# Row maxima transposed in f32 and split behind PSUM, with key products and queries around the shift's wait

**Trace summary.** How to read it: one execution, slowest core, us unless ns; L and a number is a source line. 1 busy time by engine, 2 the same in 40 slices (tenths; PEclk the granted TensorE clock), 3 DMA queues, 4 the chain that set the end, 5 groups by cost and what they waited for, 6 DMA issues and landing times.

```text
span 376.4 us, 5683 instructions
## 1 busy us (share of the span) xinstructions
PE 302.5 (80%) x1791; PEld 248.1 (66%) x1792; DVE 186.5 (50%) x600; ACT 149.7 (40%) x309; POOL 168.5 (45%) x188
## 2 busy tenths in 40 slices
PE   2687979998999999731979999999999990376594
PEld 2455758777777888631458888888888880175473
DVE  4875574573553202458524333333333432978844
ACT  4324424553334335112044444544454450477321
POOL 6650196254213204015646666666666541724700
PEclk9989996996997559755699999999999997598658
DMA  7900005106003000000011111111111205300012
GB/s 210 332 1 2 0 0 169 57 2 195 3 1 85 0 0 21 8 28 0 10 42 37 48 44 42 40 44 42 42 42 42 44 21 165 75 0 0 1 30 84
DMA packets 20933, 18.86 MB, mean 50 GB/s; under 512 B 2179, under 2 KB 17283, under 8 KB 20912
## 3 DMA queue, kind: packets, MB, share of 16 engines
q1 hardware_dynamic: 18416, 13.48, 12.0%
q0 software_dynamic: 2496, 5.12, 5.1%
HBM read 13.94 MB, written 4.65 MB: 49 GB/s over the span
## 4 chain that ended last, share of the span: by engine, by line
PE 66%; DVE 16%; issue 7%; ACT 4%; DMA 3%; POOL 3%; SPq 0%; DVEq 0%; ACTq 0%; POOLq 0%
PE ps_T L1513 9%; PE ps_acc L1297 8%; PE ps_acc L1522 6%; PE ps_B L1282 3%; PE ps_A L1197 3%; PE ps_A L1198 3%; PE ps_A L1199 3%; DVE sb_negmax L828 3%; PE ps_B L1197 3%; PE ps_B L1199 3%; PE ps_B L1198 3%; PE ps_A L1256 2%; PE ps_B L1283 2%; PE ps_B L1284 2%; PE ps_T L1579 2%
## 5 line engine op out<-in xcount | busy, mean ns | idle before, releaser
L1085 DVE TENSOR_TENSOR sb_work<-sb_work,ps_B 128x512 f32<-128x512 f32 x39 | 26.8, 688 | 72.0 <-PE ps_B L1199 54.7
L491 POOL DMA_INDIRECT expert_rows<-sb_work,sb_didx x39 | 38.4, 984 | 37.9 <-DVE sb_work L1092 37.9
L1297 PEld LDWEIGHTS ps_acc<-sb_vblk,sb_probs 124*128 124x128 f32 (+1 forms) x320 | 46.5, 219 | 3.3 <-ACT sb_probs L578 1.5
L578 ACT ACTIVATE sb_probs<-ps_B 124x512 f32<-124x512 f32 (+1 forms) x40 | 23.9, 597 | 57.3 <-PE ps_B L1284 57.3
L1297 PE MATMUL ps_acc<-sb_vblk,sb_probs 124*128 124x27 f32 (+1 forms) x320 | 44.8, 285 | 1.2 <-DVE sb_O L886 1.2
L484 POOL DMA_INDIRECT sb_work<-normed_rows,sb_gidx x39 | 38.1, 976 | 15.7 <-issue 11.3
L674 ACT ACTIVATE sb_TF<-ps_acc 128x512 f32<-128x512 f32 x39 | 23.3, 598 | 49.3 <-PE ps_acc L1522 49.3
L1513 PE MATMUL ps_T<-sb_down_w,sb_TF 128*128 x312 | 41.4, 276 | 0.6 <-DVE sb_work L1092 0.6
L1513 PEld LDWEIGHTS ps_T<-sb_down_w,sb_TF 128*128 128x128 f32 x312 | 37.9, 192 | 4.4 <-issue 1.0
L828 DVE TENSOR_REDUCE sb_negmax<-ps_A 128x4 f32<-128x308 f32 x64 | 28.1, 472 | 22.6 <-PE ps_A L1257 22.6
L400 POOL TENSOR_SCALAR sb_offset<-sb_mv 128x4 f32<-128x4 f32 x12 | 2.9, 240 | 66.7 <-DVE sb_mv L760 66.6
(11 more groups left out here) (263 smaller groups left out, 660.4 us busy)
## 6 DMA issues: line engine op xcount, KB each, us to landing
sb_work<-in_w_gate SPq DMA_DIRECT2D x8, 256.0 KB, 5.9
sb_work<-in_w_up SPq DMA_DIRECT2D x8, 256.0 KB, 2.9
sb_down_w<-in_w_down SPq DMA_DIRECT2D x8, 256.0 KB, 4.2
sb_work<-expert_rows SPq DMA_DIRECT2D x8, 256.0 KB, 4.7
sb_X<-in_x SPq DMA_DIRECT2D x4, 256.0 KB, 6.1
normed_rows<-sb_XN SPq DMA_DIRECT2D x4, 256.0 KB, 3.2
out<-sb_X SPq DMA_DIRECT2D x4, 256.0 KB, 2.3
sb_work<-normed_rows,sb_gidx POOLq DMA_INDIRECT x39, 2.5
```

The lines of the kernel that those rows point to most:

```text
L491: pool.indirect_dma_start(out=expert_d, out_offset=bass.IndirectOffsetOnAxis(ap=didx[:, s:s + 1], axis=0), in_=Y[:, n, :], in_offset=None) ...
L578: act.activation(probs[0:rows_of(c), n % 3, :], ringB[n % 2][0:rows_of(c), :], ACT.Exp, scale=DK ** -0.5).then_inc(exp_done, 1)
L1085: dve.tensor_tensor(HH[:, u, :], SG[:, u, :], ringB[u][:, :], ALU.mult).then_inc(h_done, 1)
L1297: ins = pe.matmul(accs[t // 2][:, a:a + 3 * OC], probs[0:m, n % 3, t * P:(t + 1) * P], vblk[0:m, b, c, :], start=(c == 0 and t % 2 == 0), ...
```

**Timings so far.**

- profiled execution, its own time: 378.18 us
- its span: 376.4 us
- TensorE matmul busy: 302.5 us (80%)
- VectorE busy: 186.5 us (50%)
- ScalarE busy: 149.7 us (40%)
- GpSimd busy: 168.5 us (45%)
- share of the chain that ended last: TensorE, VectorE: 66%, 16%

**Reference program.**

```python
scores = jnp.einsum('bhqd,bhkd->bhqk', qh, kh) / np.sqrt(DK).astype(np.float32)
keep = (padding_mask[:, None, None, :] != 0) & (attn_mask[None, None, :, :] != 0)
scores = jnp.where(keep, scores, -jnp.inf)
probs = jax.nn.softmax(scores, axis=-1)
ctx = jnp.einsum('bhqk,bhkd->bhqd', probs, vh)
```

**Patch.** The shift is no longer split into two bf16 parts on VectorE ahead of its transposes. TensorE transposes the f32 maxima; ScalarE copies the result to bf16 rows 0 to 15 of Z, and VectorE writes the remainder to rows 32 to 47. The mask's 77 key rows move to rows 64 to 127 and 48 to 60, and the rows of the selector with them, so the mask, padding and selector come in ten transfers where there were three, behind two memsets. The pair products are cut into key products and the mask product; in the first batch, key products of two chunks stand ahead of the transposes and the next batch's queries behind them. VectorE's release of the context is given in two halves. Two turns of x lie at other chunks.

```diff
+KEY_ROWS = ((P // 2, 0, P // 2), (LO + H, P // 2, SK - P // 2))
+SHIFT_ROWS = ((0, 96, H), (LO, 96 + H, H))
+ZERO_ROWS = ((H, SK, LO - H), (LO + H + SK - P // 2, SK + LO - H, 96 - SK - LO + H))
...
+X_AT, NORM_AT = {(0, 7): 2, (1, 2): 3}, {(0, 5): 2, (0, 9): 3}
...
-            sp_eng.dma_start(maskt, mask_t).then_inc(mask_in, 16)
-            sp_eng.dma_start(padi[:, :], pad_t).then_inc(mask_in, 16)
-            sp_eng.dma_start(sel[:, :], select).then_inc(sel_in, 16)
+            sp_eng.wait_ge(ones_done, 2)
+            for to, at, m in KEY_ROWS:
+                sp_eng.dma_start(maskt[to:to + m], mask_t[at:at + m]).then_inc(mask_in, 16)
+                sp_eng.dma_start(padi[to:to + m, :], pad_t[at:at + m]).then_inc(mask_in, 16)
+            for to, at, m in (*KEY_ROWS, *SHIFT_ROWS, *ZERO_ROWS):
+                sp_eng.dma_start(sel[to:to + m, :], select[at:at + m]).then_inc(sel_in, 16)
...
-            pool.memset(Z[64:P, :, :], 0.0).then_inc(ones_done, 1)
+            pool.memset(maskt[0:P // 2].bitcast(F32), 1.0).then_inc(ones_done, 1)
+            pool.wait_ge(ones_done, 1)
+            pool.memset(padi[0:P // 2, :].bitcast(F32), 1.0).then_inc(ones_done, 1)
...
-                act.activation(Z[96:96 + 2 * H, b, :], T1[0:2 * H, 0:S // 2].bitcast(BF16), ACT.Copy).then_inc(t1_freed, 1)
+                act.activation(Z[0:H, b, :], T1[0:H, :], ACT.Copy).then_inc(shift_high, 1)
...
-            def shift_out(b):
-                dve.wait_ge(a_freed, a_job("max", b, UNITS - 1) + 1)
-                if b >= 1:
-                    dve.wait_ge(t1_filled, t1("shift", b - 1) + 1)
-                then(dve.tensor_copy(shift[:, :, 0:H], negmax[:, :, :]))
-                dve.tensor_tensor(shift[:, :, H:2 * H], negmax[:, :, :], shift[:, :, 0:H], ALU.subtract).then_inc(shift_done, 1)
+            def shift_low(b):
+
+                dve.wait_ge(shift_high, b + 1)
+                dve.tensor_tensor(Z[LO:LO + H, b, :], T1[0:H, :], Z[0:H, b, :], ALU.subtract).then_inc(t1_freed, 1)
...
-                ins.then_inc(o_done, 1)
+                    if t % 2 == 1:
+                        ins.then_inc((o_first, o_done)[t // 2], 1)
...
-                        if c == 7:
-                            shift_out(b + 1)
+                        if c == 8:
+                            shift_low(b + 1)
...
-                pe.wait_ge(shift_done, b + 1)
+                pe.wait_ge(a_freed, a_job("max", b, UNITS - 1) + 1)
                 for t in range(TB):
-                    ins = pe.transpose(T1[0:2 * H, t * P // 2:(t + 1) * P // 2].bitcast(BF16), shift[:, t, :], ident_bf[:, :])
+                    ins = pe.transpose(T1[0:H, t * P:(t + 1) * P], negmax[:, t, :], ident)
                 ins.then_inc(t1_filled, 1)
 
-            def pair_scores(b, c):
+            def pair_keys(b, c):
...
-                pe.matmul(o, sel[:, pair_at(c):pair_at(c) + m], Z[:, b, :], start=False, stop=True,
+
+            def pair_mask(b, c):
+
+                n, m = NC * b + c, rows_of(c)
+                if c == 0:
+                    pe.wait_ge(t1_freed, t1("shift", b) + 1)
+                pe.matmul(ringB[n % 2][0:m, :], sel[:, pair_at(c):pair_at(c) + m], Z[:, b, :], start=False, stop=True,
                           skip_group_check=True).then_inc(b_filled, 1)
...
+            pair_keys(0, 0)
+            pair_keys(0, 1)
             turn_shift(0)
+            queries(1)
             for b in range(B):
                 for c in range(NC):
-                    pair_scores(b, c)
-                    if c == 0 and b + 1 < B:
+                    if (b, c) not in ((0, 0), (0, 1)):
+                        pair_keys(b, c)
+                    pair_mask(b, c)
+                    if c == 0 and 1 <= b < B - 1:
                         queries(b + 1)
```

More of the change, by code:

```diff
@@ L29 @@
 UNITS = TB * H // GH
+LO = 32
+KEY_ROWS = ((P // 2, 0, P // 2), (LO + H, P // 2, SK - P // 2))
+SHIFT_ROWS = ((0, 96, H), (LO, 96 + H, H))
+ZERO_ROWS = ((H, SK, LO - H), (LO + H + SK - P // 2, SK + LO - H, 96 - SK - LO + H))
 NC = 2 * NH
@@ L69, in pair_at @@
     return c // NH * HW + c % NH * CH
-T0_USES = ([("x", 0), ("x", 1), ("v", 1), ("x", 2), ("o", 0), ("x", 3), ("y", 0)]
+T0_USES = ([("x", 0), ("x", 1), ("v", 1), ("x", 2), ("x", 3), ("o", 0), ("y", 0)]
            + [(k, b) for b in (1, 2, 3) for k in ("o", "y")])
@@ L165, in xattn_moe_xattn_lora_kernel @@
         negmax = sb("negmax", [P, TB, H])
-        shift = sb("shift", [P, TB, 2 * H], BF16)
         O = sb("O", [P, TB, D])
@@ L170, in xattn_moe_xattn_lora_kernel @@
         flag2 = sb("flag2", [P, NT])
-        padf = sb("padf", [SK, 2, B])
-        padk = sb("padk", [SK, B], BF16)
-        padi = sb("padi", [SK, B], I32)
+        padf = sb("padf", [P, B])
+        padk = sb("padk", [P, B], BF16)
+        padi = sb("padi", [P, B], I32)
         L = sb("L", [P, NT, E])
@@ L204, in xattn_moe_xattn_lora_kernel @@
                    for t in (O[:, :, :], XN[:, 1, :, :])]
-        maskt = probs[0:SK, 0, :].bitcast(I32)
-        keept = probs[0:SK, 1, 0:S // 2].bitcast(BF16)
-        maskz = probs[0:SK, 2, :]
+        maskt = probs[:, 0, :].bitcast(I32)
+        keept = probs[:, 1, 0:S // 2].bitcast(BF16)
+        maskz = probs[:, 2, :]
         onehot = work[:, 0:2048].bitcast(BF16).rearrange("p (q i) -> p q i", i=P)
@@ L283, in xattn_moe_xattn_lora_kernel @@
         b_filled, exp_done, pv_done = sem("b_filled"), sem("exp_done"), sem("pv_done")
-        v_filled, v_done, o_done = sem("v_filled"), sem("v_done"), sem("o_done")
-        keep_done, pad_done, ones_done, z_done, z_pool, shift_done = (
-            sem(n) for n in ("keep_done", "pad_done", "ones_done", "z_done", "z_pool", "shift_done"))
+        v_filled, v_done, o_first, o_done = (sem(n) for n in ("v_filled", "v_done", "o_first", "o_done"))
+        keep_done, pad_done, ones_done, z_done, z_pool, shift_high = (
+            sem(n) for n in ("keep_done", "pad_done", "ones_done", "z_done", "z_pool", "shift_high"))
         ln_stats, ln_rstd, ln_done = sem("ln_stats"), sem("ln_rstd"), sem("ln_done")
@@ L405, in _ @@
             then(pool.memset(power[:, :], -0.5))
-            pool.memset(Z[64:P, :, :], 0.0).then_inc(ones_done, 1)
+            pool.memset(maskt[0:P // 2].bitcast(F32), 1.0).then_inc(ones_done, 1)
+            pool.wait_ge(ones_done, 1)
+            pool.memset(padi[0:P // 2, :].bitcast(F32), 1.0).then_inc(ones_done, 1)
             for n in range(2):
                 rows_ = slice(P // 2 * (1 - n), P // 2 * (2 - n))
-                pool.wait_ge((ones_done, kb_zero)[n], 1)
+                pool.wait_ge((ones_done, kb_zero)[n], 2 - n)
                 pool.memset(KB[rows_, :, n, :, :].bitcast(F32), 0.0).then_inc(kb_zero, 1)
@@ L431, in _ @@
                     scale_and_offset(1, offset_early)
-                pool.tensor_scalar(Z[0:SK, b, :], maskz, padf[:, 0, b:b + 1], None, ALU.add).then_inc(z_pool, 1)
+                pool.tensor_scalar(Z[:, b, :], maskz, padf[:, b:b + 1], None, ALU.add).then_inc(z_pool, 1)
             for n in range(2):
@@ L622, in _ @@
                         turned("o", b - 1)
[L623 to L626, removed]
+                    if (b, c) in NORM_AT:
+                        norm_early(NORM_AT[b, c], 0)
+                    if (b, c) in X_AT:
+                        turned("x", X_AT[b, c])
                     if b >= 1 and c == 7:
@@ L790, in _ @@
             second_parts(3, early_lo[:, WQD:], raw[:, WQD:], early_hi[:, WQD:])
-            dve.wait_ge(mask_in, 32)
+            dve.wait_ge(ones_done, 2)
+            dve.wait_ge(mask_in, 64)
             dve.tensor_scalar(keept, maskt, 0, None, ALU.not_equal).then_inc(keep_done, 1)
@@ L795, in _ @@
             dve.tensor_scalar(maskz, maskt, 0, HARD, ALU.is_equal, ALU.mult)
-            dve.tensor_scalar(padf[:, 0, :], padi[:, :], 0, HARD, ALU.is_equal, ALU.mult).then_inc(pad_done, 1)
+            dve.tensor_scalar(padf[:, :], padi[:, :], 0, HARD, ALU.is_equal, ALU.mult).then_inc(pad_done, 1)
             dve.wait_ge(pad_done, 1)
-            dve.wait_ge(ones_done, 1)
             dve.wait_ge(keys_hi_done, 3)
@@ L810, in _ @@
             keys_half(0, 1)
-            dve.tensor_scalar(Z[0:SK, 0, :], maskz, padf[:, 0, 0:1], None, ALU.add).then_inc(z_done, 1)
+            dve.tensor_scalar(Z[:, 0, :], maskz, padf[:, 0:1], None, ALU.add).then_inc(z_done, 1)
             def queries_lo(b):
@@ L861, in _ @@
             then(dve.tensor_scalar(flags[:, :].rearrange("p (b t) -> p t b", t=TB),
-                                   T1[:, 0:NT].rearrange("p (t b) -> p t b", b=B), 0.0, 3e38, ALU.is_equal, ALU.mult))
+                                   T1[:, 0:NT].rearrange("p (t b) -> p t b", b=B), float(P - SK), 3e38, ALU.is_equal, ALU.mult))
             then(dve.tensor_scalar(flag2[:, :], flags[:, :], 1e10, None, ALU.mult))
@@ L874, in _ @@
                     x_lo(1)
-            shift_out(0)
+            shift_low(0)
             def context(b):
@@ L959, in _ @@
```

(16 more changed lines are left out.)

**Forecast.** The prediction saw the chain of waits at each change of batch as the path, and TensorE's half clock behind them as the larger term: 379.6 - 5.1 (path) - 6.5 (clock) = 368 us, range 359 to 377.

**After the run.** Change in run time: -4.1%.

The changed kernel took 362.58 us (median of 6, 357.91 to 363.17) against 380.53 us before (median of 6, 377.07 to 382.63). The ratio is 0.9591, 95% interval 0.9505 to 0.9678: 18 us faster by the medians, 4.1% by the ratio. The profiled execution after took 357.91 us with a span of 356.1 us, the fastest of its six; the one before took 378.18 us with a span of 376.4 us.

What follows compares the result with a forecast made beforehand.

Steps and rivals of the forecast that it cites:

- the path of the waits: Changes of batch: idle waits, first batch and halved context release together take 5.1 us off the path.
- Idle waits: TensorE ahead of the three later shift transposes: idle 1.54, 1.01 and 0.85 us until VectorE's subtraction ends; 3.4 us removed.
- First batch: Wait at the first batch's shift: two key products and the queries fill it, worth about 0.6 us.
- Halved release of the context: VectorE's context release, 1.14 us for four tiles: halved, weighing starts about 0.55 us sooner in two batches, 1.1 us.
- The clock: TensorE at about half clock behind the waits: full clock saves some 18 us, 6.5 counted, since the cause isn't shown.
- Norms and contexts in the last batch: Last batch, at full clock up to 12 us shorter: norms and contexts would also begin to bind; no size given.
- The head: Kernel start: SyncE awaits two memsets, issues ten transfers for three, 2.9 us more; delayed data seems in time, nothing counted.
- the 383 us: Slower side: 2.9 us of issues delay the head, half-clock stretches stay or grow; about 383 us, slower by over 1%: 0.08.

**Why the prediction was right, and which term was too small.**

The change made the kernel 18 us faster, 362.58 us against 380.53; forecast were 368 us, in a range of 359 to 377. The main cause is TensorE's clock. Before, at each change of batch, TensorE waited idle for VectorE to split the softmax shift, and behind each wait its clock fell to half (1.2 of 2.4 GHz): for about 6 and 7 us at the first two, for about 24 us in the last batch. In the changed kernel the clock stays at 1.00 in all three places. That the falls are what cost the time is shown by a kernel that keeps the old code and its waits and only gives TensorE throwaway products in them: it took 364.99 us against 380.43, with the clock at 1.00 behind the waits, which is 15.4 of the 18 us by the medians (95% interval 10 to 21 us).

The sum came out nearer than its terms: 5.1 us were expected on the path of the waits and 6.5 from the clock, where the runs below show about 3 and 15 us. That the first was too large hid a part of what the second lacked, and that was luck.

Point by point:

- **Idle waits, 3.4 us expected.** The mechanism held: the 1.54, 1.01 and 0.85 us of idle time ahead of the transposes are gone from the trace. With the old wait put back alone (2.4 us idle in all) the changed kernel took 365.55 us, 3.0 more. Not all of the gain reached the end of each batch. From the second batch's transposes to the third's, where a fall worth about 3 us went as well, only 2.12 us were gained (29.98 us became 27.86): at 57 to 60 us TensorE is busy for 2.31 of 3 us. It now comes sooner to the next batch's maxima, and waits for VectorE, which takes 3.02 us for a key product while GpSimd is busy.
- **First batch, 0.6 us expected.** Mis-sized: the first batch's transposes start 0.21 us sooner (29.23 for 29.44), and the first score product of the next batch 0.22 us sooner (34.32 for 34.54). The queries were done sooner, but the two exponentials and query copies of ScalarE and VectorE stand behind them as before.
- **Halved release of the context, 1.1 us expected.** The wait went: the weighings stood idle for it for 1.2 us in all before, and wait 0.1 us in all now. No run takes this part alone, so that it shortened the kernel by as much is not shown.
- **The clock, 6.5 us expected of some 18.** This is the term that was too small. The prediction took a third of what the half-clock stretches were worth, because that "the shorter waits cause these falls isn't shown": a longer wait in the first batch was followed by none. With the waits filled, 15.4 us went; with the last wait alone filled, 14.0 us (366.47 us). The ground of the doubt was a single execution: in the profiles of four other kernels that keep that wait of the first batch (1.15 us), a fall of 3.3 to 6.9 us stands at it or some 2 us behind it. The doubt itself was half right: idle time isn't the only thing that counts. With the old wait put back into the changed kernel (0.15, 1.42 and 0.85 us idle) the time was 365.55 us and the profile has no fall behind the three waits; with it put back twice over (4.86, 1.90 and 1.33 us) there were falls again, behind the first two at once and in the last batch some 4 us later, at 377.31 us, 8.1 of them the idle time itself. In the other direction, the old kernel with its waits unchanged and 0.5 us of f32 transposes added behind each took 368.59 us. With idle time added instead (0.6 us at the last two waits, but 3.7 at the first) it took 380.53 us and all three falls came, the last one for only 3 us.
- **Two parts of the change tend the same way.** It took the idle time away, and it made the transposes f32, which gives TensorE more to do just there (0.60 us for a batch's four, 0.39 for the bf16 ones). The old waits filled with products kept the clock with bf16 transposes, and added f32 transposes kept it in a profiled execution with the idle time left, though less surely (two of four executions were at 371.52 and 373.57 us). No run takes the idle time away without giving TensorE other work there, so how the gain divides between the two is not shown.
- **Norms and contexts in the last batch were expected to begin to bind.** They hardly did: from its transposes to its last weighing 37.67 us became 26.16, as short as the third batch (26.12).
- **The head.** It was expected to cost nothing on the path for 2.9 us more of issuing. That was right: with ten transfers for three the first maximum came 0.2 us later; the 383 us by which it could have ended slower did not come.

The Trainium skill, "TensorE: Matmul & The Clock Gate", section "Part 1: The HAM clock gate", says that "the default state is throttled, and activity releases the throttle". The traces agree in part: throwaway products in the waits kept the clock at 1.00, and with more idle time in them the stretches behind the first two still showed 0.57. But in the last batch of the kernel before the clock was at 0.52 with TensorE busy for 25.00 of 25 us, so being busy, as a profile counts it, did not release it there.

What stays open is what exactly makes the clock fall, and for how long: the same 0.85 us ahead of the last batch was followed by a fall in one order of work and by none in the other, and the last batch's fall lasted 23.9 us in the kernel before and 3 us with the longer waits.

**What to carry to other kernels.**

A short wait on TensorE is to be priced with the stretch behind it: look at the granted clock there, and count what half the clock costs until it recovers (here 0.85 us of waiting stood ahead of 24 us at half the clock). Before a chain is rebuilt, throwaway products in the wait tell how much of the price is clock: here 15.4 of 18 us. A kernel whose falls come in some executions and not in others scatters, so several executions are to be compared, and one profile without a fall doesn't show that a wait is harmless, as the wait of the first batch here.

**What the hardware showed that I had not expected.**

- The same program can have the falls or not. Of 21 executions of the kernel before whose clock was recorded, 20 had a mean granted clock of 0.841 to 0.873 and took 375.25 to 382.98 us; one had 0.893 and took 364.46 us, about the time of the changed kernel.
- VectorE's two small writes of the shift (128 x 64) took 0.20 and 0.23 us in the first batch, with GpSimd idle, and up to 1.44 and 2.46 us at the later ones, with GpSimd busy. In the kernel with three more VectorE copies of 128 x 16 in the shift chain, those took up to 2.41 us each, and the subtraction, which there started after GpSimd's instruction had ended, took 0.22 to 0.23 us at all four batches. The Trainium skill, "GPSIMD Engine Reference", section "Key points", says that GpSimd shares its SBUF interfaces with VectorE and names instructions with two SBUF inputs as contending; the subtraction is one, and its 2.46 us agrees. By these rows it is VectorE's writes beside a busy GpSimd that made the old wait long; no run moves GpSimd's work away to show it.
